# A mixture-of-experts stage with its blocks cut into tiles of at most three, narrow tiles first

## The diff under test

An expert's b blocks become ceil(b / 3) tiles. 3 x ceil(b / 3) - b of them, none to two, are narrow and come first; the rest are wide. Six blocks are two wide tiles in place of three narrow ones, five are a narrow and a wide one in place of a wide and a narrow one, seven are 2 + 2 + 3 in place of 3 + 2 + 2, two and four stay as they are. VectorE computes the counts (b x 43 + 86, shifted right by 7, is ceil(b / 3)), the tiles' places in the table and a new word; the packing of the word is partly behind the table's row. Each engine's loops run over the narrow tiles first, then over the wide ones. GpSimd counts the landed adds in a register. Constants that only the old layout used are gone.

```diff
@@ expert_bounds
-            word = eng.value_load(bounds[0:1, 0, bass.ds(e, 1)], min_val=8, max_val=264 * TMAX + 7)
-            why = "VectorE counts at most TMAX tiles"
-            first = nc.s_assert_within(word // 256, 0, TMAX - 1, skip_runtime_bounds_check_because=why)
-            after = nc.s_assert_within(word % 256 // 8, 1, TMAX, skip_runtime_bounds_check_because=why)
-            return first, after, word % 8 // 4, word % 2, word % 4 // 2
+            word = eng.value_load(bounds[0:1, bass.ds(e, 1)], min_val=1, max_val=WORD_MAX)
+            why = "VectorE counts at most TMAX tiles, and at most two narrow ones in an expert"
+            first = nc.s_assert_within(word // 1024, 0, TMAX - 1, skip_runtime_bounds_check_because=why)
+            after = nc.s_assert_within(word % 1024 // 32, 1, TMAX, skip_runtime_bounds_check_because=why)
+            narrow = nc.s_assert_within(word % 32 // 8, 0, 2, skip_runtime_bounds_check_because=why)
+            return first, after, narrow
@@ gpsimd, tile and its loop
-                pool.wait_ge(y_added, block * 16 + 16)
+                pool.wait_ge(y_added, pool.snap(added, min_val=16, max_val=48 * TMAX))
+                pool.sem_inc(adds_landed, 1)
...
+                pool.reg_alu(added, added, 16 * width, ALU.add)
                 move_scores(t + 1)
...
-                with pool.If(odd):
-                    tile(t0, e, t0 * 2 + odd0, WIDE)
+                _, t1, narrow = expert_bounds(pool, e)
+                with pool.If(narrow):
+                    tile(t0, e, 2)
                 with pool.Else():
-                    tile(t0, e, t0 * 2 + odd0, 2)
-                with pool.If(more):
-                    with pool.Fori(t0 + 1, t1) as t:
-                        tile(t, e, t * 2 + odd1, 2)
+                    tile(t0, e, WIDE)
+                with pool.If(narrow // 2):
+                    tile(second(t0), e, 2)
+                rest = pool.snap(t0 + 1 + narrow // 2, max_val=TMAX)
+                with pool.If(rest < t1):
+                    with pool.Fori(rest, t1) as t:
+                        tile(t, e, WIDE)
@@ vector, the count of tiles (the loops of ScalarE and VectorE change as GpSimd's)
+            meanwhile(dve.tensor_scalar(parts_i[:, 0, :], parts_i[:, 2, :], 43.0, 86.0, ALU.mult, ALU.add), 5)
+            meanwhile(dve.tensor_scalar(parts_i[:, 0, :], parts_i[:, 0, :], 7, None, ALU.logical_shift_right), 6)
+            dve.tensor_copy(parts[:, 0, 1:E + 1], parts_i[:, 0, :]).then_inc(dve_step, 1)
+            steps[0] += 1
+            meanwhile(dve.scalar_tensor_tensor(parts[:, 1, 1:E + 1], parts_i[:, 0, :], float(WIDE), parts_i[:, 2, :],
+                                               ALU.mult, ALU.subtract), 7)
...
+            meanwhile(dve.tensor_tensor_scan(before[:, :], seg2[:, :], parts[:, 0, :], 0.0, ALU.mult, ALU.add), 8)
+            meanwhile(dve.scalar_tensor_tensor(scrap[:, 0, :], before[:, 0:E], float(WIDE), own[:, :], ALU.mult,
+                                               ALU.mult, accum_out=col_a[:, :]), 9)
+            then(dve.tensor_scalar(col_q[:, :], k_f[:, 1:2], col_m[:, :], col_a[:, :], ALU.min, ALU.add))
+            dve.tensor_scalar(place[:, :], iota_r[:, 0:SLOTS], k_f[:, 0:1], col_q[:, :], ALU.subtract, ALU.is_equal
+                              ).then_inc(place_ready, 1)
...
-            meanwhile(dve.tensor_scalar(col_z[:, :], col_z[:, :], k_one[:, :], k_move[:, :], ALU.is_equal,
-                                        ALU.mult), 10)
-            meanwhile(dve.tensor_scalar(col_q[:, :], col_z[:, :], col_a[:, :], k_col[:, :], ALU.add, ALU.add), 11)
-            dve.tensor_scalar(place[:, :], iota_r[:, 0:SLOTS], col_q[:, :], None, ALU.is_equal
-                              ).then_inc(place_ready, 1)
@@ tensor
-            def turn_x(n, turned_whole):
+            def turn_x(n, width, bound):
                 pe.wait_ge(x_gathered, n * (16 * WIDE))
-                with pe.If(turned_whole == n):
+                with (pe.If(bound == n) if width == 2 else pe.If(n < bound)):
                     turn_block(2)
...
             def keep_bounds(word, n):
-                pe.reg_mov(is_odd[n], word % 8 // 4)
-                pe.reg_mov(first_tile[n], word // 256)
-                pe.reg_mov(first_narrow[n], word // 256 + word % 8 // 4)
-                pe.reg_mov(end_narrow[n], word % 256 // 8)
-                pe.reg_mov(turned_whole[n], word % 256 // 8 * (word % 4 // 2))
+                first, after, narrow = word // 1024, word % 1024 // 32, word % 32 // 8
+                pe.reg_mov(first_tile[n], first)
+                pe.reg_mov(first_wide[n], first + narrow)
+                pe.reg_mov(end_tile[n], after)
+                pe.reg_mov(whole_at[n], (first + narrow) * (word % 8 // 4))
+                pe.reg_mov(whole_below[n], after + word % 4 // 2)
...
-                    with pe.If_ne(is_odd[n], 0):
-                        tile(pe.snap(first_tile[n], min_val=0, max_val=TMAX - 1), e, n, WIDE)
-                    with pe.If_lt(first_narrow[n], end_narrow[n]):
-                        with pe.Fori(first_narrow[n], end_narrow[n]) as t:
+                    with pe.If_lt(first_tile[n], first_wide[n]):
+                        with pe.Fori(first_tile[n], first_wide[n]) as t:
                             tile(t, e, n, 2)
+                    with pe.If_lt(first_wide[n], end_tile[n]):
+                        with pe.Fori(first_wide[n], end_tile[n]) as t:
+                            tile(t, e, n, WIDE)
```

More of the change, by code:

```diff
@@ L75, in metaformer_kernel @@
         k_f = sb("k_f", [P, 2])
[L76 to L79, removed]
+        seg2 = sb("seg2", [P, E + 2])
         seg = sb("seg", [P, E, HALF])
@@ L190, in metaformer_kernel @@
         parts_i = sb("parts_i", [P, 3, E], I32)
-        parts = sb("parts", [P, 3, E + 2])
-        before = sb("before", [P, 2, E + 2])
-        odd_m = sb("odd_m", [P, E])
+        parts = sb("parts", [P, 2, E + 2])
+        before = sb("before", [P, E + 2])
         scrap = sb("scrap", [P, 2, E])
         col_a = sb("col_a", [P, 1])
-        col_z = sb("col_z", [P, 1])
+        col_m = sb("col_m", [P, 1])
         col_q = sb("col_q", [P, 1])
         place = sb("place", [P, SLOTS])
-        many = sb("many", [1, E])
-        flags = sb("flags", [1, E])
-        bounds = sb("bounds", [1, 2, E + 1], I32)
+        wides = sb("wides", [1, E])
+        wide_next = sb("wide_next", [1, E])
+        any_wide = sb("any_wide", [1, E])
+        word = sb("word", [1, E])
+        bounds = sb("bounds", [1, E + 1], I32)
         pos3 = sb("pos3", [P, 2, HALF, E])
@@ L310, in metaformer_kernel @@
         adds_begun = sem("adds_begun")
+        adds_landed = sem("adds_landed")
         whi_done = sem("whi_done")
@@ L338, in expert_bounds, with second @@
         def expert_bounds(eng, e):
-            word = eng.value_load(bounds[0:1, 0, bass.ds(e, 1)], min_val=8, max_val=264 * TMAX + 7)
-            why = "VectorE counts at most TMAX tiles"
-            first = nc.s_assert_within(word // 256, 0, TMAX - 1, skip_runtime_bounds_check_because=why)
-            after = nc.s_assert_within(word % 256 // 8, 1, TMAX, skip_runtime_bounds_check_because=why)
-            return first, after, word % 8 // 4, word % 2, word % 4 // 2
+            word = eng.value_load(bounds[0:1, bass.ds(e, 1)], min_val=1, max_val=WORD_MAX)
[4 more added lines that the diff above has]
+            return first, after, narrow
+        def second(first):
+            if isinstance(first, int):
+                return first + 1
+            return nc.s_assert_within(first + 1, 1, TMAX - 1, skip_runtime_bounds_check_because="a tile follows it")
+        WORD_MAX = 1056 * TMAX + 31
         PIECES = [[j] for j in range(HJ - 2)] + [[], [HJ - 2, HJ - 1]]
@@ L398, in _ @@
             load_expert(sp, 1)
-            sp.wait_ge(bounds_ready, 2)
+            sp.wait_ge(bounds_ready, 1)
             for e in range(2, E):
@@ L432, in _ @@
             pool.memset(seg[:, :, :], 1.0).then_inc(pool_step, 1)
-            pool.memset(seg2[:, :, :], 1.0).then_inc(pool_step, 1)
+            pool.memset(seg2[:, :], 1.0).then_inc(pool_step, 1)
             pool.memset(own[:, :], 1.0).then_inc(pool_step, 1)
@@ L437, in _ @@
             pool.memset(seg[:, :, 0:1], 0.0).then_inc(consts_made, 1)
-            pool.memset(seg2[:, :, 0:1], 0.0).then_inc(consts_made, 1)
+            pool.memset(seg2[:, 0:1], 0.0).then_inc(consts_made, 1)
             pool.memset(parts[:, :, :], 0.0).then_inc(consts_made, 1)
-            pool.memset(bounds[:, 0, E:], 8).then_inc(consts_made, 1)
+            pool.memset(bounds[:, E:], 32).then_inc(consts_made, 1)
             pool.affine_select(out=own[:, :], in_=own[:, :], compare_op=ALU.is_ge, fill=0.0, base=0,
@@ L549, in _ @@
             gather(0)
-            pool.wait_ge(bounds_ready, 2)
-            t0, odd0 = 0, 0
+            pool.wait_ge(bounds_ready, 1)
+            t0 = 0
             for i in range(WIDE):
@@ L560, in _, with tile @@
```

(127 more changed lines are left out.)

## The program it belongs to

```python
def _L0_ffn_ref(x, Wg, W1, b1, W2, b2):
    B, L, D, H, E, K = (8, 4096, 256, 1024, 8, 2)
    b, l, d = x.shape
    xt = x.reshape(-1, d)
    T = xt.shape[0]
    gate = jax.nn.softmax(xt @ Wg, axis=-1)
    topv, topi = jax.lax.top_k(gate, K)
    topv = topv / (jnp.sum(topv, axis=-1, keepdims=True) + 1e-06)
    scores = jnp.zeros((T, E), dtype=xt.dtype).at[jnp.arange(T)[:, None], topi].set(topv)
    out = jnp.zeros_like(xt)
    for e in range(E):
        h = jax.nn.gelu(xt @ W1[e] + b1[e], approximate=False)
        ye = h @ W2[e] + b2[e]
        out = out + ye * scores[:, e:e + 1]
    return out.reshape(b, l, d)
...
t = _to_tokens(x)
t = t + _L0_ffn_ref(_ln_t(t), L0_ffn_Wg, L0_ffn_W1, L0_ffn_b1, L0_ffn_W2, L0_ffn_b2)
```

## Where the time went without the edit

| what | value |
| --- | --- |
| times of three runs | 393.2, 394.11, 394.75 us; median 394.11 us |
| span of the profiled execution | 391.8 us, 8350 instructions |
| own time of the profiled execution | not among the records; its span is 2.3 us under the median time |
| granted clock of TensorE, mean of the span | 0.974 |
| busy: PE, PEld | 358.1 us (91%), 324.4 us (83%) |
| busy: DVE, ACT, POOL | 257.1 us (66%), 253.7 us (65%), 180.8 us (46%) |
| first layer's groups of 256 and 384 columns (each of three lines) | x240 and x32 in the stage of the experts |
| second layer's groups (each of three lines) | x288 |
| GELU on ScalarE (line 826) | x136 |
| scatter-adds (line 579), gathers (line 531) | x36, x57 |

### Profiler output for the unedited kernel

The page is one execution under the profiler, slowest core; times in us unless marked ns, Lnnn a source line. Parts: engine busy times, 40 slices in busy tenths (PEclk is TensorE's granted clock), DMA queues, the critical chain, the costliest instruction groups (busy, mean ns, idle before and its releaser), DMA issues.

```text
span 391.8 us, 8350 instructions
## 1 busy us (share of the span) xinstructions
PE 358.1 (91%) x2500; PEld 324.4 (83%) x2501; DVE 257.1 (66%) x650; ACT 253.7 (65%) x555; POOL 180.8 (46%) x233
## 2 busy tenths in 40 slices
PE   5989978999999988799999999999999999999950
PEld 4435456888788977799999999999999999999950
DVE  5859378688676899466539556894467764944530
ACT  1496557668666777486559656887568865875520
POOL 5800000002005555505776765777566547756562
PEclk9999999999999968999999999999999999999995
DMA  7810000000003377523833483375733734333342
GB/s 266 281 47 2 0 1 2 0 2 0 0 3 109 119 297 252 195 90 94 234 67 46 107 229 56 59 238 118 224 66 57 228 68 69 55 56 61 51 63 32
DMA packets 22966, 38.63 MB, mean 99 GB/s; under 512 B 2576, under 2 KB 17296, under 8 KB 22800
## 3 DMA queue, kind: packets, MB, share of 16 engines
q1 hardware_dynamic: 14896, 25.41, 19.1%
q0 software_dynamic: 8032, 12.82, 18.4%
HBM read 28.85 MB, written 9.37 MB: 98 GB/s over the span
## 4 chain that ended last, share of the span: by engine, by line
PE 74%; DVE 10%; ACT 5%; issue 4%; POOL 4%; DMA 1%; POOLq 0%; DVEq 0%; ACTq 0%
PE banks L1287 12%; PE banks L1289 12%; PE banks L1288 12%; PE banks L1627 9%; PE banks L1631 9%; PE banks L1629 8%; PE banks L1402 3%; PE banks L1325 3%; PE banks L1586 2%; ACT prob L683 2%; POOL xg L531 1%; DVE expx L924 1%; ACT pt_hi L692 1%; PE banks L1472 1%; DVE hot_q L1087 1%
## 5 line engine op out<-in xcount | busy, mean ns | idle before, releaser
L826 ACT ACTIVATE h_raw<-banks,b1t 128x256 f32<-128x256 f32 (+1 forms) x136 | 68.1, 501 | 64.4 <-PE banks L1289 64.4
L1233 DVE TENSOR_TENSOR h_lo<-h_raw,h_hi 128x256 fp32r<-128x256 f32 (+1 forms) x136 | 58.7, 439 | 65.8 <-ACT h_hi L829 64.6
L1627 PE MATMUL banks<-w_hi,h_hi 128*128 128x256 f32 x288 | 83.0, 288 | 0.5 <-DVE h_lo L1233 0.5
L1631 PE MATMUL banks<-w_hi,h_lo 128*128 128x256 f32 x288 | 81.4, 283 | 0.0
L1629 PE MATMUL banks<-w_lo,h_hi 128*128 128x256 f32 x288 | 81.4, 283 | 0.0
L579 POOL DMA_INDIRECT out_rows<-y_out,idx_out x36 | 65.8, 1827 | 32.5 <-DVE y_out L1224 22.3
L1287 PE MATMUL banks<-x_hi,w_hi 128*128 128x256 f32 (+1 forms) x272 | 79.0, 290 | 0.5 <-DVE x_lo L1263 0.5
L1289 PE MATMUL banks<-x_hi,w_lo 128*128 128x256 f32 (+1 forms) x272 | 78.6, 289 | 0.0
L1288 PE MATMUL banks<-x_lo,w_hi 128*128 128x256 f32 (+1 forms) x272 | 78.6, 289 | 0.0
L531 POOL DMA_INDIRECT xg<-xn_rows,idx_in x57 | 59.3, 1041 | 27.8 <-POOL idx_in L525 16.3
L829 ACT ACTIVATE h_hi<-banks,b1t 128x256 fp32r<-128x256 f32 (+1 forms) x136 | 68.1, 501 | 0.0
(11 more groups left out here) (220 smaller groups left out, 661.4 us busy)
## 6 DMA issues: line engine op xcount, KB each, us to landing
w_raw<-in_w SPq DMA_DIRECT2D x16, 1024.0 KB, 7.9
xn_rows<-xn SPq DMA_DIRECT2D x2, 1056.0 KB, 4.7
x<-in_x_tok SPq DMA_DIRECT2D x4, 512.0 KB, 6.2
out_rows<-x SPq DMA_DIRECT2D x1, 2048.0 KB, 9.3
b2b<-in_b SPq DMA_DIRECT2D x1, 1024.0 KB, 4.8
xg<-xn_rows,idx_in POOLq DMA_INDIRECT x57, 3.3
out_rows<-y_out,idx_out POOLq DMA_INDIRECT x36, 3.9
out_rows<-x POOLq DMA_DIRECT2D x1, 384.0 KB, 3.2
```

Source lines behind the costliest of these rows:

```text
L826: act.activation(h_raw[j % RING][:, 0:w], banks[:, j % RING, 0:w], ACT.Gelu, bias=bias)
L1233: dve.tensor_tensor(h_lo[:, j, 0:w], h_raw[j % RING][:, 0:w], h_hi[:, j, 0:w].bitcast(F32), ALU.subtract).then_inc(h_split, 1)
L1627: pe.matmul(out, h_hi[:, j, r], w_hi[e % 2][:, c], start=j == 0 and i < 2, stop=False, skip_group_check=width == WIDE)
L1631: ins = pe.matmul(out, h_lo[:, j, r], w_hi[e % 2][:, c], start=False, stop=j == HJ - 1, skip_group_check=width == WIDE)
```

## Timing with the edit

The edit cost 1.3% of the run time.

The changed kernel took 399.57 us in the median against 394.43 us: 1.0126 times the kernel before, 95% interval 1.0092 to 1.0160. It is slower, and outside the predicted range. Measured a second time, with the experiments, it gave 399.79 us and 1.0116 (1.0076 to 1.0156); one of these ten runs was in the slow state, and without it the median is 399.33 us, against 394.41 us for the kernel before on the same chip.

The account below looks back on a forecast made before the run. The prediction took TensorE to set the time from 162.2 us on. Its sum, -2.0 us for fewer tiles, +2.0 us for the wide last tile, -0.3 us for the table, gave -0.3 us: 393.8 us, between 391.6 and 396.0.

Parts of the forecast that it names:

- Three experts of six blocks save 2.0 us: TensorE's expert tiles: three experts take two wide tiles in place of three narrow, 17 tiles become 14, about -2.0 us.
- From the start of the experts TensorE's matmuls follow each other without gaps, so only their lengths count: From 162.2 us on TensorE sets the time; a hidden step takes 2.12 us wide, 1.44 us narrow.
- The wide last tile costs 2.0 us at the end: Behind the last matmul: three scatter-adds in place of two, GpSimd starting them 1.94 us apart, about +2.0 us.
- Nothing else changes at the end: Kernel's end: not stated; the only term there is the third scatter-add, about +2.0 us.
- The table is ready 0.3 us sooner: Ahead of the experts: VectorE's shorter count brings the table's matmul, which waits 0.68 us for the placement, perhaps 0.3 us forward.
- The rival named: the sequencer stalls at tile boundaries, 396.5 us: Extra loops and registers stall TensorE's sequencer 0.2 us in each of 14 tiles, 2.8 us; slower by over 0.5%: chance 0.16.

## Review

### Why the prediction was wrong

The prediction was 393.8 us, from three terms, and a range of 391.6 to 396.0 us; the kernel took 399.57 us. The main cause of the loss is a gather that comes too late for one tile and makes TensorE wait 2.2 to 2.5 us for it: with VectorE's work thinned out there, the kernel took 395.77 us against 399.33 us. Beside it the end of the kernel grew by 4.1 us, where 2.0 us were reckoned.

- *Three experts of six blocks save 2.0 us.* Right. The last two experts have 2 and 6 blocks, which the prediction had only guessed from one instruction fetch. Where the first matmul of the experts starts at the same time as before, 162.19 us, the last one starts at 375.79 us in place of 377.68 us: 1.9 us, in the run whose late gather was mended by taking work off VectorE. Either stretch also holds about 1 us of small pauses of other kinds: before, two starts of TensorE lie 0.8 us apart at 279.85 us, and in that run the first tile takes 12.70 us in place of 12.01 and the mended one 12.82 in place of 12.50.
- *From the start of the experts TensorE's matmuls follow each other without gaps, so only their lengths count.* This step failed. It was read from the old order of tiles and carried to the new one. An expert's first tile is the one in which VectorE also splits the next expert's weights. Before, a wide tile came first in its expert, so its three adds fell into a tile without that work; now wide tiles come last, and their adds fall into the next expert's first tile. Where two experts in a row begin with a narrow tile (the fifth and the sixth), GpSimd is done with the adds late, issues the gather for the tile after next behind them, and is held up while VectorE runs without a gap: the third issue took 4.88 us in place of about 1. TensorE waits 2.2 to 2.5 us for the rows in the four traces that have this stall. The tile lasts 15.6 to 17.3 us in place of 12.5, the most where the granted clock also fell to half (1.2 GHz) behind the wait, as in two of the four. With most of VectorE's subtraction left out in that one tile, the third issue took 1.15 us, TensorE did not wait for the rows, and the kernel took 395.77 us, against 399.33 us for the changed kernel on the same chip: 3.6 of the 4.9 us that it had lost there. The hold-up itself could be seen before the change: there one add took 4.08 us beside the same work of VectorE, where others took 1.6 us, but no matmul waited behind it.
- *Why only there.* The third and the seventh expert also take a wide tile's adds in a narrow first tile, but a wide tile follows them, and it asks for its successor's rows later: the transposes start 265.20 - 253.82 = 11.4 us behind the first GELU of the third expert's first wide tile, and 342.58 - 334.86 = 7.7 us behind that of the seventh expert's narrow one. And the third issue of the gather was not held up as long there: in the third expert it took 1.22 us, though VectorE ran without a gap beside it too. So a gapless VectorE does not always cost 4.88 us; what else decides it is not known.
- *The wide last tile costs 2.0 us at the end.* Right: without the last tile's third add, 16.4 us passed from the last matmul to the end in place of 18.2 us, and the kernel took 397.78 us, 1.6 us less.
- *Nothing else changes at the end.* This was not said, but the sum has no term for it, and it failed too. GpSimd's DRAIN, the last long instruction of the program, took 4.30 us before and 6.86 us after: 2.6 us on the path that sets the end. The new counter does not cause it: the old kernel with the counter ends in 4.20 us and takes 394.14 us. With nine gathers added to the changed kernel, so that it issues 93 indirect DMAs as the old one does, the DRAIN took 4.41 us. Fewer tiles mean fewer gathers, 84 indirect DMAs in place of 93, and a longer DRAIN went with that each time. That their number is the cause is not shown.
- *The table is ready 0.3 us sooner.* It is, but that brought nothing. Where the granted clock ahead of it was the same, the table's matmul started at 151.22 us in place of 151.70 us and the first gather was issued at 153.12 us in place of 153.79 us, but the first matmul of the experts started at 162.19 us in both.
- *The rival named: the sequencer stalls at tile boundaries, 396.5 us.* It did not occur; a narrow tile still takes 12.0 us where the next one is narrow too, and a wide one 17.1 to 17.6 us (17.1 us before), boundaries included. Its price of 0.2 us for a boundary was worked out from no row.

With the stall out, the sum closes between two traces with the same half clock ahead of the experts: 391.8 us before, less 1.9 us, more 1.9 us for the add and 2.6 us for the DRAIN, is 394.4 us, and the span was 394.1 us. (The medians of these two kernels on one chip, 394.41 and 395.77 us, lie 1.4 us apart and not 2.3: the profiled execution of the kernel before was shorter than its median.) The stall adds 3.0 to 4.8 us to that in the four traces that have it. In the first trace of the changed kernel another 1.4 us lie ahead of the experts, where it has stretches of half clock that the trace of before lacks. That part differs from execution to execution: five traces with the same program up to there have the first matmul of the experts between 161.38 and 163.95 us.

What stays open: why the DRAIN is longer with fewer indirect DMAs, or whether it is their number at all. The run with nine more gathers also ends on gathers in place of adds, and 83 and 84 indirect DMAs gave the same 6.86 us. And the order of wide tiles first was tried only in a variant that stalled VectorE elsewhere (406.2 us), so its own worth is not known.

### What to carry to other kernels

Fewer and larger tiles move work that is off the critical path, here scatter-adds and gathers on GpSimd, into other tiles; ask of each tile what the queue behind it still has to issue, and whether the rows that the next one needs can land in time, for every sequence of widths that the data give. A slack read from the old order says nothing on a new one. And price the end by itself: the last tile's own adds, and what the engine does once they have landed.

### What the runs showed of the hardware

- A gather of GpSimd took 0.94 to 1.56 us to issue in the kernel before, and 4.88 us in one place of the changed kernel (4.88 or 4.89 us in four traces), where VectorE ran back to back on `tensor_tensor` with both inputs in SBUF. Thinning VectorE's work alone brought it to 1.15 us. Not every issue beside a busy VectorE is held up: the one ahead of it took 1.11 us, with VectorE on the scores and one difference of weights, and one in the third expert took 1.22 us, from 257.18 us on, with VectorE on the same `tensor_tensor` work without a gap. The Trainium skill, "GPSIMD Engine Reference", section Specifications, has GpSimd share its SBUF interfaces with VectorE, with contention from VectorE instructions with two SBUF inputs; the issue of 4.88 us agrees with that, the one of 1.22 us does not show it. The Trainium skill, "SBUF — State Buffer", section Who interferes with whom, infers that `tensor_tensor` does not hold up the writing of descriptors. Here only `tensor_tensor` ran on VectorE between 304.07 and 308.85 us, and the issue ended at 308.95 us; the measurement decides against that inference for this issue.
- GpSimd's DRAIN at the end of the program took 4.20 to 4.41 us with 93 indirect DMAs and 6.86 us, the same in five traces, with 84 or 83.
- TensorE's wait at one place of the schedule, 2.45 us in one trace and 2.20 us in another, was followed there by half the granted clock (1.2 GHz) for some 3 us; waits of 2.35 and 2.22 us at the same place in two more traces were not.
